# Router scores taken from the Wv product and the queries, and expert choices, counts and row scatters two slots earlier

**Profiler page.** The page is one execution under the profiler, slowest core; times in us unless marked ns, Lnnn a source line. Parts: engine busy times, 40 slices in busy tenths (PEclk is TensorE's granted clock), DMA queues, the critical chain, the costliest instruction groups (busy, mean ns, idle before and its releaser), DMA issues.

```text
span 395.4 us, 10026 instructions
## 1 busy us (share of the span) xinstructions
PE 365.6 (92%) x2634; PEld 342.0 (86%) x2634; DVE 317.7 (80%) x1354; ACT 271.0 (69%) x646; POOL 220.5 (56%) x377
## 2 busy tenths in 40 slices
PE   7699999999999999999999999999899978999940
PEld 6599999999999999999999999878788867888830
DVE  2958898898898898898898899868699854777693
ACT  3256877877777777778778775668687865878730
POOL 6102232576575565666565656447777777666650
PEclk9879999999999999999999999999999998999985
DMA  6883674664764754845845834241334424333846
GB/s 213 248 295 104 197 237 141 206 229 139 255 199 160 265 169 169 276 136 203 286 118 221 280 86 122 58 95 41 89 85 116 120 70 128 96 89 88 354 137 223
DMA packets 57846, 66.65 MB, mean 169 GB/s; under 512 B 5920, under 2 KB 49200, under 8 KB 57792
## 3 DMA queue, kind: packets, MB, share of 16 engines
q1 hardware_dynamic: 51520, 55.15, 44.5%
q0 software_dynamic: 4320, 8.92, 6.6%
q10 hardware_dynamic: 1952, 1.94, 1.4%
HBM read 53.88 MB, written 12.11 MB: 167 GB/s over the span
## 4 chain that ended last, share of the span: by engine, by line
PE 75%; DVE 7%; issue 7%; POOL 5%; DMA 4%; ACT 1%; SPq 0%; POOLq 0%; DVEq 0%; ACTq 0%
PE ps L1521 22%; PE ps L1486 16%; PE ps L1680 10%; PE ps L1503 10%; PE ps L1717 6%; PE ps L1706 3%; POOL parts L655 2%; PE ps L1472 2%; PE ps L1656 2%; PE ps L1548 2%; DVE base_all L1359 1%; DMA blk_x<-rows_in 1%; DVE attention L1353 1%; DMA attention<-parts 1%; POOL rows_in L582 1%
## 5 line engine op out<-in xcount | busy, mean ns | idle before, releaser
L1521 PE MATMUL ps<-attention,ctx_sb 128*128 128x128 f32 (+1 forms) x832 | 107.5, 278 | 0.0
L1521 PEld LDWEIGHTS ps<-attention,ctx_sb 128*128 128x128 f32 (+1 forms) x832 | 99.1, 192 | 0.0
L655 POOL DMA_INDIRECT parts<-ctxt_in,blk_x x71 | 70.0, 986 | 27.6 <-ACT ctxt_in L869 15.8
L582 POOL DMA_INDIRECT rows_in<-kept,place x64 | 72.5, 1133 | 17.6 <-issue 17.6
L727 ACT ACTIVATE attention<-ps 128x512 f32<-128x512 f32 x96 | 55.6, 597 | 19.3 <-PE ps L1503 19.3
L970 DVE CUSTOM_DVE_ANT_0 attention<-ps,mbias 128x1608 f32<-128x1608 f32 x32 | 58.5, 1827 | 7.4 <-issue 6.5
L1503 PE MATMUL ps<-ident,attention 128*128 128x128 f32 (+1 forms) x416 | 64.0, 275 | 0.0
L549 POOL TENSOR_TENSOR rstd<-ve,minus_half 128x2 f32<-128x2 f32 x32 | 22.9, 714 | 72.0 <-DVE ve L1031 72.0
L712 ACT ACTIVATE attention<-attention,ebias 128x1601 f32<-128x1601 f32 x32 | 52.3, 1635 | 8.9 <-DVE ebias L988 8.7
L1486 PE MATMUL ps<-ctxt_high,gt_high 128*128 128x402 f32 x128 | 50.8, 397 | 3.9 <-DVE smax L970 3.5
L1503 PEld LDWEIGHTS ps<-ident,attention 128*128 128x128 f32 (+1 forms) x416 | 51.3, 143 | 3.2 <-issue 0.2
(11 more groups left out here) (164 smaller groups left out, 787.8 us busy)
## 6 DMA issues: line engine op xcount, KB each, us to landing
ctxt_in<-ctx_cols SPq DMA_DIRECT2D x16, 800.5 KB
ctx_sb<-ctx_rows SPq DMA_DIRECT2D x16, 768.0 KB
mbias<-mbias_dram SPq DMA_DIRECT2D x15, 800.5 KB, 5.8
blk_x<-rows_in SPq DMA_DIRECT2D x71, 65.0 KB, 1.9
attention<-parts SPq DMA_DIRECT2D x6, 512.0 KB, 6.4
x_in<-x SPq DMA_DIRECT2D x16, 128.0 KB, 2.1
wup_in<-w_up_t SPq DMA_DIRECT2D x8, 256.0 KB, 4.8
out<-base_all ACTq DMA_DIRECT2D x6, 256.0 KB, 2.9
```

What stands on the lines that cost most here:

```text
L582: pool.indirect_dma_start(rows_in, bass.IndirectOffsetOnAxis(ap=place[:, c, u:u + 1], axis=0), kept[:, u % KEPT, c], None).then_inc(s_scat ...
L655: pool.indirect_dma_start(parts, bass.IndirectOffsetOnAxis(ap=blk_x[:, m % XR, D:D + 1].bitcast(I32), axis=0), blk_y[:, m % YR], None).the ...
L1521: last = pe.matmul(ps_o[:, 0:P], ctx_sb[0:n, j, t], probs_t[0:n, t * P:(t + 1) * P], start=t == 0, stop=t == KT - 1)
```

**Starting point.**

| | before |
|---|---|
| median of 3 runs | 395.43 us (394.34 to 396.28) |
| the profiled execution | 397.19 us, its span 395.4 us |
| mean granted TensorE clock | 0.971 of full speed |
| TensorE matmul busy | 365.6 us (92%) |
| TensorE weight load busy | 342.0 us (86%) |
| VectorE busy | 317.7 us (80%) |
| ScalarE busy | 271.0 us (69%) |
| GpSimd busy | 220.5 us (56%) |
| chain that ended last | TensorE 75%, VectorE 7%, issue 7%, GpSimd 5%, DMA 4%, ScalarE 1% |

**Reference program.**

```python
x = x + attention(layernorm(x), ctx, mask, Wq, bq, Wk, bk, Wv, bv)     # one head, D = 128
xn = rms_norm(layernorm(x), norm_scale)                                # D = 128
scores = xn @ w_router.T                                               # 8 experts
scores_topk, idx = top_k(scores, 2)
weights = softmax(scores_topk)
up = moe_linear(xn, idx, w_up);  u, gate = split(up)                   # hidden 256
down = moe_linear(u * silu(gate), idx, w_down)
out = sum(down * weights) + layernorm(x) + x                           # as the reference adds its skips
```

**Change tried.** The router weights are scaled by norm_scale, and the mean of each column over the 128 channels is subtracted, so that their product with a row needs no subtraction of the row's mean. The product of Wv and these weights is appended to Wv as eight columns, so that the Wv product of a unit gives eight router columns beside its 128. The share of x comes from the turned, normalised queries (times_router), scaled back by variance times reciprocal deviation (scale_xw), plus the share of bv. The eight scores lie behind the row in x1; the best two are taken from there, and the row's second normalisation enters only as a scale of the exponential of their difference. turn_row, copy_turned_row and route are gone. Choices, counts, ranks, places and scatters come two slots earlier, the tables of the blocks too, and the last rank and table steps seven blocks earlier. Wv is also loaded turned, the router weights and norm_scale by ScalarE's queue, and the other constants before the first context rows. The diff, cut to its core:

```diff
-    LAST_RANK = 12
+    LAST_RANK = 5
...
+                wait(pool, s_lg, QT * (b - 1))
                 for t in range(QT):
-                    last = pool.tensor_tensor(x1[:, 2 * j + t], x_in[:, j, t], bv_rows[:], ALU.add)
-                last.then_inc(s_xb, 1)
+                    pool.tensor_tensor(x1[:, 2 * j + t, 0:D], x_in[:, j, t], bv_rows[:], ALU.add)
+                pool.wait_ge(s_xw, b + 1)
+                pool.tensor_tensor(x1[:, 2 * j:2 * j + QT, D:D + E], xw[:, j],
+                                   bvw_rows[:].unsqueeze(1).broadcast_to([P, QT, E]), ALU.add).then_inc(s_xb, 1)
...
                 b = u // 2
-                coefficients(u // 4, u % 4)
                 if u % 2 == 0:
-                    if b >= 3:
-                        scatter(4 * (b - 3))
+                    coefficients(u // 4, u % 4)
                     if b >= 2:
-                        count_batch(b - 2)
-                        name_results(b - 2)
-                    if b >= 3:
-                        scatter(4 * (b - 3) + 1)
+                        scatter(4 * (b - 2))
+                        scatter(4 * (b - 2) + 1)
                 else:
+                    if b >= 1:
+                        count_batch(b - 1)
+                    coefficients(u // 4, u % 4)
                     if b + 2 < B:
                         rstd_of_x((b + 2) // 2, b % 2)
                     if b + 1 < B:
                         make_xb((b + 1) // 2, (b + 1) % 2)
-                    if b >= 3:
-                        scatter(4 * (b - 3) + 2)
-                        scatter(4 * (b - 3) + 3)
+                    if b >= 2:
+                        scatter(4 * (b - 2) + 2)
+                    if b >= 1:
+                        name_results(b - 1)
+                    if b >= 2:
+                        scatter(4 * (b - 2) + 3)
...
-            slot(UNITS)
+            scatter(4 * (B - 2))
+            scatter(4 * (B - 2) + 1)
+            coefficients(B // 2, 0)
+            count_batch(B - 1)
+            scatter(4 * (B - 2) + 2)
+            scatter(4 * (B - 2) + 3)
             for m in range(NB):
-                if m == 3:
-                    slot(UNITS + 1)
-                if m == 7:
-                    count_batch(B - 1)
+                if m == 5:
                     name_results(B - 1)
-                n = m - 8
-                if n >= 0 and n % 3 == 0 and n // 3 < 4 * TOP_K:
-                    scatter(TOP_K * (UNITS - 4) + n // 3)
+                n = m - LAST_RANK - 2
+                if n >= 0 and n % 3 == 0 and n // 3 < 2 * TOP_K:
+                    scatter(4 * (B - 1) + n // 3)
                 send_result(m)
...
-            def copy_turned_row(u):
-
-                act.wait_ge(s_rt, u + 1)
-
-                wait(act, s_logits, u - 1)
-                act.activation(xnt[:, u % 2], ps_misc[:, 0:P], ACT.Copy).then_inc(s_rtc, 1)
-
...
                 act.wait_ge(s_sd, u + 1)
+                act.wait_ge(s_coef, u + 1)
 
                 wait(act, s_gates, u - 1)
-                act.activation(e2[:, u % 2], sdiff[:], ACT.Exp).then_inc(s_e2, 1)
+                act.activation(e2[:, u % 2], sdiff[:], ACT.Exp, scale=rstd2[:, u % 2, 1:2]).then_inc(s_e2, 1)
...
+            act.wait_ge(s_xwp, 1)
+            act.activation(bvw_rows[:], ps_o[:, 2 * E:3 * E], ACT.Copy)
+            act.activation(wv_sb[:, D:D + E], ps_o[:, E:2 * E], ACT.Copy).then_inc(s_wvc, 1)
             split_ctxt(0, 1)
...
+            def scale_xw(i, j):
+
+                b = 2 * i + j
+                dve.wait_ge(s_xwp, b + 1)
+                if b == 0:
+                    dve.wait_ge(s_wvc, 1)
+
+                wait(dve, s_xb, b - 1)
+                source = ps_o[:, 3 * E:3 * E + QT * E] if b == 0 else ps_misc[:, XW:XW + QT * E]
+                for t in range(QT):
+                    last = dve.tensor_scalar(xw[:, j, t], source[:, t * E:(t + 1) * E], ve1[:, j, t:t + 1],
+                                             rstd1[:, j, t:t + 1], ALU.mult, ALU.mult)
+                last.then_inc(s_xw, 1)
...
-                dve.scalar_tensor_tensor(x1[:, r], ps_o[:, 0:D], rsum[:, r:r + 1], x1[:, r], ALU.mult,
+                dve.scalar_tensor_tensor(x1[:, r], ps_o[:, 0:D + E], rsum[:, r:r + 1], x1[:, r], ALU.mult,
                                          ALU.add).then_inc(s_x1, 1)
...
                 if is_unit(u + 1):
                     maximum(i, k + 1)
                     bias_sum(i, k + 1)
-                if is_unit(u - 3):
-                    gates_sum(i, k - 3)
+                if is_unit(u - 1):
+                    best(i, k - 1)
                 if is_unit(u + 1):
                     bias(i, k + 1)
                 if is_unit(u):
@@ -1134,23 +1156,24 @@
                 if u == UNITS - 2:
                     split_block(0)
                     split_up_weights(i)
+                if is_unit(u - 1):
+                    best_index(i, k - 1)
                 if is_unit(u - 2):
-                    best(i, k - 2)
-                if is_unit(u - 3):
-                    gates_hot(i, k - 3)
-                    gates_first(i, k - 3)
+                    gates_sum(i, k - 2)
+                if is_unit(u - 1):
+                    best_difference(i, k - 1)
+                    best_number(i, k - 1)
                 if is_unit(u - 2):
-                    best_index(i, k - 2)
+                    gates_first(i, k - 2)
                 if is_unit(u + 4):
                     ln1_stats(i + 1, k // 2)
-                if is_unit(u - 3):
-                    gates_second(i, k - 3)
+                if is_unit(u - 1):
+                    gates_hot(i, k - 1)
                 if is_unit(u - 2):
-                    best_difference(i, k - 2)
-                    best_number(i, k - 2)
+                    gates_second(i, k - 2)
                 if is_unit(u + 4):
                     ln1_moments(i + 1, k // 2)
-                if u == FIRST_UNITS + 4:
+                if u == FIRST_UNITS + 2:
                     table_full()
...
                     query_bias(*((i, 1) if k == 1 else (i + 1, 0)))
+                    scale_xw(*((i, 1) if k == 1 else (i + 1, 0)))
                 if is_unit(u - 1):
                     post(i, k - 1)
-                if is_unit(u - 3):
-                    gates_sum(i, k - 3)
-                if is_unit(u - 1):
                     ln2_stats(i, k - 1)
-                if is_unit(u - 3):
-                    gates_hot(i, k - 3)
-                if is_unit(u - 1):
+                    best(i, k - 1)
                     ln2_moments(i, k - 1)
-                if is_unit(u - 3):
-                    gates_first(i, k - 3)
-                if is_unit(u - 1):
+                    best_index(i, k - 1)
                     ln2_var(i, k - 1)
                 if is_unit(u + 1):
                     maximum(*following)
                     bias_sum(*following)
-                if is_unit(u - 3):
-                    gates_second(i, k - 3)
+                if is_unit(u - 1):
+                    best_difference(i, k - 1)
                 if is_unit(u + 1):
                     bias(*following)
+                if is_unit(u - 1):
+                    best_number(i, k - 1)
                 if is_unit(u - 2):
-                    best(i, k - 2)
+                    gates_sum(i, k - 2)
                 if is_unit(u + 3):
                     ln1_var(i + 1, k // 2)
-                if is_unit(u - 2):
-                    best_index(i, k - 2)
                 if is_unit(u):
                     last_probs_t(i, k)
                 if is_unit(u - 2):
-                    best_difference(i, k - 2)
-                    best_number(i, k - 2)
+                    gates_first(i, k - 2)
+                if is_unit(u - 1):
+                    gates_hot(i, k - 1)
                 if k == 3 and is_unit(u + 1):
                     split_up_weights(i)
+                if is_unit(u - 2):
+                    gates_second(i, k - 2)
                 if is_unit(u + 3):
                     ln1_norm(i + 1, k // 2)
-                if u >= 5:
-                    find_places((u - 5) // 2)
-                if u == FIRST_UNITS + 5:
+                if u >= 3:
+                    find_places((u - 3) // 2)
+                if u == FIRST_UNITS + 3:
                     table_rows()
...
+            dve.wait_ge(s_router, 32)
+            dve.tensor_scalar(wr_sb[:], wr_in[:], norm_col[:], None, ALU.mult).then_inc(s_wr, 1)
             dve.wait_ge(s_wqk, 1)
             dve.tensor_copy(wqk_sb[:], ps_turn[:, 0, 0:D])
             dve.tensor_copy(wqbk_rows[:], ps_turn[:, 0, D:2 * D + 1])
             dve.tensor_copy(side_sb[:], ps_turn[:, 0, 2 * D + 1:2 * D + 2]).then_inc(s_wqkc, 1)
+            dve.wait_ge(s_wrsum, 1)
+            dve.scalar_tensor_tensor(wrc_sb[:], ps_o[:, 0:E], -1.0 / D, wr_sb[:], ALU.mult, ALU.add).then_inc(s_wrc, 1)
...
+            scale_xw(0, 0)
             dve.wait_ge(s_iota, 1)
-            dve.wait_ge(s_consts, N_CONSTS)
```

(188 more changed lines are left out.)

17 lines of the change are left out of this document (removed).

**Predicted.** TensorE was taken to bound the attention part and, except for one hole at 318 to 328 us, the block part. 3.5 + 5.5 + 0.9 + 1.2 - 1.7 = 9.4 us less gave 386.0 us, range 382.5 to 390.5.

**After the run.** Run time went down by 1.4%.

| | before | after |
|---|---|---|
| median of 4 runs each, side by side | 394.88 us (393.44 to 396.28) | 389.31 us (388.89 to 390.37) |
| ratio, with 95% interval | | 0.9862 (0.9825 to 0.9899) |
| the profiled execution, its span | 397.19 us, 395.4 us | 390.37 us, 387.6 us |
| TensorE matmul busy | 365.6 us | 358.9 us |
| VectorE busy | 317.7 us | 321.6 us |

The change took 1.4% off, 5.6 us by the medians. The two profiled spans differ by 7.8 us: the profiled execution of before is one of its longer ones. Twelve later runs of that kernel had spans of 392.2 to 395.6 us. So a difference read between the two traces can be some 2 us larger than that of the medians.

What follows compares the result with a forecast made beforehand.

Steps and rivals of the forecast that it cites:

- the order of the last row scatters: Block part, 318 to 334 us: last scatter with block 16 instead of 29 removes TensorE's hole and slow clock, 5.5 us less.
- Tables two slots sooner: Slots 26 and 27: the block tables meet layer-norm work on VectorE that slot 29 has not, 1 us more.
- One transpose less for each unit: Attention part: one 128-column transpose per unit leaves TensorE, 0.11 us each on the chain, 3.5 us less over 32 units.
- the router products: Attention units: the routing product, 0.12 us on the chain, returns as an eight-column product from the queries; nothing counted.
- The wait for the first block's rows: Before the first block: TensorE's wait for block rows goes with the earlier order, 0.9 us less.
- The wait for counts: TensorE's 1.8 us wait for counts mostly goes with the earlier order, 1.2 us less.
- The start: Kernel start: router weights prepared ahead of the query product and ScalarE's context split waiting for TensorE, about 0.7 us more.
- The rival, counts that come too late for the rank product in the same slot: Attention batches: TensorE waits 1 us for GpSimd's counts in each of 14, time about 400 us; chance of slower 0.04.

**Why the time fell by 1.4%, and which terms of the forecast were off.**

The forecast was 386.0 us with a range of 382.5 to 390.5 us, from a sum of 9.4 us saved. The measured 389.31 us lies in the range, towards its upper end, but the saving is 5.6 us: the mechanisms were mostly there, and the sum was too large, above all because it priced the early tables too low.

The main cause of the gain is the order of the last row scatters. In the kernel before, GpSimd sent the last scatter with block 29, and the load of block 41, which waits for all scatters, came too late: TensorE stood for 4.0 us in the profiled execution, and behind that its granted clock was 0.72 for 6 us, a mean of its two levels, 1.2 and 2.4 GHz. Denser scatters alone, put into the kernel before, took 395.77 us to 391.68 us (ratio 0.9893, 0.9856 to 0.9931), 4.1 us less. The old scatter order put back into the changed kernel took it from 389.31 to 394.39 us, 5.1 us more by the medians and 3.6 us by the ratios to the kernel before (0.9862 and 0.9954), which ran 0.9 us slower in the second comparison; in the traces the stretch around the hole is 5.0 us longer with the old order. The forecast named this part and put it at 5.5 us, the hole and slow clock of one profile, which was of one of the kernel's longer executions: the size was 0.4 to 2 us too large.

- **Tables two slots sooner: cost put at 1 us, measured at about 3. This is the largest miss of the sum.** The forecast saw that the work on the block tables would meet the next batch's layer norm on VectorE, and took most of it for hidden. VectorE's batch from one context split to the next took 19.71 us with the tables in it and 14.95 us a batch earlier, and TensorE lost 3.5 us between 222 and 245 us. With the tables alone put back into the old slots the kernel took 386.58 us (0.9774 of before), 2.7 us less than the changed kernel by the medians and 3.5 us by the ratios, and TensorE lost 0.04 us in that stretch. The Trainium skill, "TensorE: Matmul & The Clock Gate", section "Architectural detail: the array is 16× 32×32, not 1× 128×128", says that VectorE takes its queue strictly in order; the trace agrees: the next context split started at 237.10 us, right behind the tables' last operation at 236.98 us, though ScalarE had finished its input at 230.57 us.
- **One transpose less for each unit: right, a little too large in size.** The forecast counted 3.5 us, 32 transposes at the 0.11 us that they took on the chain, and nothing for the router products, which were to come back from the queries at the same price. Over ten batches a batch became 0.19 us shorter, where two transposes are 0.22 us; over all 16 batches that is an estimated 3.0 us, if the others save as much. That the products cost nothing more holds: two route products a batch took 0.12 us each and made the products behind them 0.10 us longer each, 0.44 us; the two products from the queries take 0.34 us together and make the Wv product behind them 0.10 us longer, again 0.44 us. So a pass of eight columns costs about 0.11 us, as much as a pass of 128 columns (16 in 1.79 us); each has its own weight tile of 128 columns to load. The Trainium skill, "TensorE: Matmul & The Clock Gate", section "LDWEIGHTS (loading the stationary operand)", says that a load's time goes by the columns of the stationary operand; by its formula 128 columns would be an estimated 107 ns. The trace agrees in the 0.11 us that a pass takes; the records of single loads are longer, 191 ns in the median, but they overlap, four of them lasting 0.60 us. That the load sets the price of these products fits the rows; no run varied it.
- **The wait for the first block's rows: gone, but almost nothing won.** The forecast let 0.9 us go because the tables come sooner. With the tables in the old slots this wait is gone all the same, so the early tables were not needed for it. In both versions TensorE then waits 0.9 us for VectorE's split of a block's rows, where the kernel before waits 0.2 us. From 222 to 270 us TensorE stands for 1.75 us in the kernel before and 1.66 us with the tables in the old slots: 0.1 us is won. Why that split is later is open; no run took it apart.
- **The wait for counts: gone in full.** The forecast counted 1.2 of 1.8 us; between 270 and 318 us TensorE is busy for 48.00 of 48 us, where it was 46.23.
- **The start: the size about as forecast, the reason not.** 0.7 us was counted, because the router weights are prepared ahead of the query product and ScalarE's context split waits for TensorE. The first run of context products begins at 26.48 to 27.18 us in the traces of the changed kernel and its two variants, and at 25.49 and 25.91 us in those of the kernel before and the one with denser scatters, which start alike: 1.0 us later in the mean. In the changed kernel the second context split of ScalarE begins at 18.10 us instead of 16.86, and what it waited for last is the load of the context, which landed at 18.07 us; the copies that wait for TensorE had begun by 16.48 us. Why the load lands later no run took apart.
- **The rival, counts that come too late for the rank product in the same slot, did not happen.** From 26 to 222 us TensorE is busy for 196.00 of 196.00 us, as before.

With sizes from the middle of these ranges, 4.6 us for the scatters, 3.0 for the transposes, 1.8 for the counts and 0.1 for the first block, less 3.1 for the tables and 1.0 for the start, the sum is 5.4 us of the 5.6 us measured. What the experiments isolated are the scatters and the tables; the other sizes are read from the traces.

**What to carry to other kernels.**

A job that only has to be done by a deadline should be placed in the slot where its engine has room, not as early as its inputs allow: these tables had slack until the first block and cost about 3 us two slots sooner, and the kernel with all of the change but the early tables, 386.58 us, is the fastest one measured here. The last transfer that releases a whole phase deserves a look of its own: sending it seven blocks sooner, one line of order, gave three quarters of what this whole change gave. A short product should be priced with what stands behind it: a product of eight columns showed only 0.12 us itself and cost another 0.10 us in the next products, together as much as a product of 128 columns. And a wait that goes is not yet time won: one of 0.8 us went here, and one of 0.2 us a few blocks later grew to 0.9 us.

**What the runs showed of the hardware that was not expected.**

A pass of eight columns cost as much on TensorE's chain as one of 128 columns, about 0.11 us, but half of it appears in the products behind it. Two such products in a row made the next product take 0.33 us instead of 0.23, one alone made the next eight or ten take 0.10 us more, and the sums per batch are equal, 0.44 us. After a hole of 2.9 us on TensorE, with the old scatter order in the changed kernel, the granted clock was 0.82 from 328 to 334 us, one of the next blocks lasted 2.73 us where a block takes 1.47, and the four blocks around the hole took 5.0 us longer in all: the hole cost some 2 us again behind it.
